# An embedding stage whose text rows are combined group by group, and expert second products with w2 as the fixed operand

## The edit

In the experts the second products take w2 as the fixed operand (128 and then 64 of its columns) and the 256 rows of a tile move. The result is transposed with respect to before, so VectorE adds b2 as a per-partition scalar into a new buffer, TensorE transposes that back (four transposes a tile), and VectorE copies it out. b1 and b2 come in one small load. In the embedding ScalarE masks the base rows tile by tile, VectorE masks the trained rows and adds in one operation per tile, all by groups; rows without a trained entry gather row (id & 255) of train_weight. Cut to its core:

```diff
-                sp.wait_ge(text_done, 1)
-                for g in range(4, len(groups)):
+                for g in words:
+                    sp.wait_ge(text_done, words[g][-1] + 1)
                     store(g)
...
+                def keep_words(g):
+
+                    act.wait_ge(base_in[g], 16 * len(words[g]))
+                    act.wait_ge(text, 22)
+                    for j in words[g]:
+                        act.activation(base[:, j, :], base[:, j, :], ACT.Copy, scale=keep[:, j:j + 1]).then_inc(kept_text, 1)
+
                 for g in range(len(groups)):
+                    if g + 1 in words:
+                        keep_words(g + 1)
...
-                pool.wait_ge(ids_in, 48)
-                for j in range(16):
-                    pool.indirect_dma_start(base[:, j, :], None, d["base_w"],
-                                            bass.IndirectOffsetOnAxis(ids[:, j:j + 1], 0)).then_inc(base_in, 16)
+                pool.wait_ge(ids_in, 16)
+                for g in words:
+                    for j in words[g]:
+                        pool.indirect_dma_start(base[:, j, :], None, d["base_w"],
+                                                bass.IndirectOffsetOnAxis(ids[:, j:j + 1], 0)).then_inc(base_in[g], 16)
                 pool.wait_ge(row_done, 1)
-                for j in range(16):
-                    pool.indirect_dma_start(train[:, j, :], None, d["train_w"],
-                                            bass.IndirectOffsetOnAxis(row[:, j:j + 1], 0)).then_inc(train_in, 16)
-                wide = [P, 16, C]
-                pool.wait_ge(base_in, 256)
-                pool.wait_ge(text, 22)
-                pool.tensor_tensor(base[:, :, :], base[:, :, :], keep[:, :].unsqueeze(2).to_broadcast(wide), ALU.mult).then_inc(kept_text, 1)
-                pool.wait_ge(train_in, 256)
-                pool.tensor_tensor(train[:, :, :], train[:, :, :], mask[:, :].unsqueeze(2).to_broadcast(wide), ALU.mult).then_inc(trained, 1)
...
+                dve.tensor_scalar(other[:, :], ids[:, :], TUNE - 1, None, ALU.bitwise_and).then_inc(spread, 1)
...
+                dve.tensor_tensor(otherf[:, :], otherf[:, :], keep[:, :], ALU.mult).then_inc(spread, 1)
+                dve.wait_ge(spread, 3)
+                dve.tensor_tensor(row[:, :], rowf[:, :], otherf[:, :], ALU.add).then_inc(row_done, 1)
...
-                    elif u == IMAGE_TILES:
-                        dve.wait_ge(kept_text, 1)
-                        dve.wait_ge(trained, 1)
-                        dve.tensor_tensor(emb[:, IMAGE_TILES:ROW_TILES, :], base[:, :, :], train[:, :, :], ALU.add).then_inc(text_done, 1)
...
+                    elif u < CLS:
+                        j, g = u - IMAGE_TILES, u // 4
+                        dve.wait_ge(kept_text, j + 1)
+                        dve.wait_ge(train_in[g], 16 * len(words[g]))
+                        dve.scalar_tensor_tensor(out=emb[:, u, :], in0=train[:, j, :], scalar=mask[:, j:j + 1], in1=base[:, j, :],
+                                                 op0=ALU.mult, op1=ALU.add).then_inc(text_done, 1)
...
+        yt = [m.sb(f"yt{k}", [P, 2, SLOTS]) for k in range(2)]
         y = [m.sb(f"y{k}", [P, SUB, C]) for k in range(2)]
-        ta = m.psum("ta", [P, 512])
-        tc = m.psum("tc", [P, 512])
+        tx = m.psum("tx", [P, 512])
+        ta, tc = tx[:, 0:SLOTS], tx[:, SLOTS:2 * SLOTS]
+        back = m.psum("back", [P, 512])
...
+                    if t > 3:
+                        sp.wait_ge(gelu_done, 6 * t - 18)
+                        sp.wait_ge(yt_done, 2 * t - 6)
+                    sp.dma_start(b12[t % 4][:, :], d["b12"][bass.ds(e, 1)].rearrange("a p s -> (a p) s")).then_inc(b_in[t % 4], 16)
                     if t > 2:
-                        sp.wait_ge(gelu_done, 6 * t - 12)
-                    sp.dma_start(b1[k][:, :], d["b1T"][bass.ds(e, 1)].rearrange("a p s -> (a p) s")).then_inc(b1_in[k], 16)
-                    if t > 2:
-                        sp.wait_ge(y_done, SUB * (t - 2))
+                        sp.wait_ge(down_done, t - 2)
                     sp.dma_start(w2[k][:, :, :], d["w2T"][bass.ds(e, 1)].rearrange("a p s c -> (a p) s c")).then_inc(w2_in[k], 16)
-                    sp.dma_start(b2[k][:, :], d["b2"][bass.ds(e, 1), :].rearrange("a c -> (a c)").partition_broadcast(P)).then_inc(b2_in[k], 16)
...
+                def turned(t):
+
+                    dve.wait_ge(down_done, t + 1)
+                    dve.wait_ge(b_in[t % 4], 16 * (t // 4 + 1))
+                    if t > 1:
+                        dve.wait_ge(back_done, t - 1)
+                    dve.tensor_scalar(yt[t % 2][:, 0, :], down[t % 2][:, 0:SLOTS], b12[t % 4][:, 6:7], None, ALU.add).then_inc(yt_done, 1)
+                    dve.tensor_scalar(yt[t % 2][0:CB, 1, :], down[t % 2][0:CB, SLOTS:2 * SLOTS], b12[t % 4][0:CB, 7:8], None, ALU.add).then_inc(yt_done, 1)
+
                 def result(t):
                     k = t % 2
                     after(dve, stored[k], 16 * SUB * (t // 2))
-                    dve.wait_ge(b2_in[t % 3], 16 * (t // 3 + 1))
-                    for j in range(SUB):
-                        dve.wait_ge(down_done, SUB * t + j + 1)
-                        dve.tensor_tensor(y[k][:, j, :], down[j % 2][:, 0:C], b2[t % 3][:, :], ALU.add).then_inc(y_done, 1)
+                    dve.wait_ge(back_done, t + 1)
+                    dve.tensor_copy(y[k][:, :, :], back[:, 0:SUB * C].rearrange("p (j c) -> p j c", c=C)).then_inc(y_done, SUB)
...
+                    k, o = t % 2, down[t % 2]
                     pe.wait_ge(w2_in[t % 3], 16 * (t // 3 + 1))
                     pe.wait_ge(gelu_done, 6 * t + 6)
+                    if t > 1:
+                        pe.wait_ge(yt_done, 2 * t - 2)
+                    for s in range(6):
+                        pe.matmul(o[:, 0:SLOTS], w2[t % 3][:, s, 0:P], ht[k][:, s, :], start=(s == 0), stop=(s == 5))
+                    for s in range(6):
+                        mm = pe.matmul(o[0:CB, SLOTS:2 * SLOTS], w2[t % 3][:, s, P:C], ht[k][:, s, :], start=(s == 0), stop=(s == 5))
+                    mm.then_inc(down_done, 1)
+
+                def turn_back(t):
+                    k = t % 2
+                    pe.wait_ge(yt_done, 2 * t + 2)
+                    if t > 0:
+                        pe.wait_ge(y_done, SUB * t)
                     for j in range(SUB):
-                        after(pe, y_done, SUB * t + j - 1)
-                        for s in range(6):
-                            mm = pe.matmul(down[j % 2][:, 0:C], ht[k][:, s, P * j:P * j + P], w2[t % 3][:, s, :],
-                                           start=(s == 0), stop=(s == 5))
-                        mm.then_inc(down_done, 1)
+                        pe.transpose(back[:, C * j:C * j + P], yt[k][:, 0, P * j:P * j + P], ident[:, :])
+                        mm = pe.transpose(back[:, C * j + P:C * j + C], yt[k][0:CB, 1, P * j:P * j + P], ident[0:CB, 0:CB])
+                    mm.then_inc(back_done, 1)
...
+                    if t > 1:
+                        turn_back(t - 2)
                 fall(LAST)
+                turn_back(LAST - 1)
+                turn_back(LAST)
```

More of the change, by code:

```diff
@@ L110, in embed @@
         row = m.sb("row", [P, 16], I32)
+        other = m.sb("other", [P, 16], I32)
+        otherf = m.sb("otherf", [P, 16])
         base = m.sb("base", [P, 16, C])
@@ L121, in embed @@
         w_in, place_in, cls_in, ids_in, ident_in = (m.sem(x) for x in ("w_in", "place_in", "cls_in", "ids_in", "ident_in"))
+        tune_in, spread = m.sem("tune_in"), m.sem("spread")
         patch_in = [m.sem(f"patch_in{k}") for k in range(RING)]
@@ L124, in embed @@
         acc_done, emb_done, text_done = m.sem("acc_done"), m.sem("emb_done"), m.sem("text_done")
-        text, kept_text, trained = m.sem("text_step"), m.sem("kept_text"), m.sem("trained")
-        row_done, base_in, train_in, stored = (m.sem(x) for x in ("row_done", "base_in", "train_in", "stored"))
+        text, kept_text = m.sem("text_step"), m.sem("kept_text")
+        row_done, stored = m.sem("row_done"), m.sem("stored")
         stat_done, mv_done, eps_done, inv_done, rstd_done, xn_done, t_done, t_out = (
@@ L132, in embed @@
         CLS = ROW_TILES
+        FIRST_TEXT = IMAGE_TILES // 4
+        words = {g: [u - IMAGE_TILES for u in groups[g] if IMAGE_TILES <= u < CLS] for g in range(FIRST_TEXT, len(groups))}
+        base_in = {g: m.sem(f"base_in{g}") for g in words}
+        train_in = {g: m.sem(f"train_in{g}") for g in words}
         N_STORES = 2 * len(groups) + 3
@@ L184, in _ @@
                 act.dma_start(ids[:, :], d["ids"]).then_inc(ids_in, 16)
-                act.dma_start(tune[:, :], d["tune_ids"].partition_broadcast(P)).then_inc(ids_in, 16)
-                act.dma_start(number[:, :], d["number"]).then_inc(ids_in, 16)
+                act.dma_start(tune[:, :], d["tune_ids"].partition_broadcast(P)).then_inc(tune_in, 16)
```

(84 more changed lines are left out.)

## The program it belongs to

```
text = where(id has a trained row, train_weight[last row with that id], base_weight[id])
h = concat([class token, patches @ W + b] + positions, text)     # 64 x 69 rows of 192
h = h + attention(layernorm(h)); h = h + ffn(layernorm(h))
# inside ffn, on t = the 4416 normed rows, f32, each row routed to its two best of 8 experts:
for e in range(8):
    he = gelu(t @ w1[e].T + b1[e])      # 192 -> 768
    ye = he @ w2[e].T + b2[e]           # 768 -> 192
    out = out + cw[:, e:e + 1] * ye
```

## Baseline

| | |
|---|---|
| median of three runs | 1274.1 us (1268.49 to 1276.87) |
| the profiled execution's own time | 1267.27 us |
| its span | 1265.0 us |
| PE busy | 1052.3 us (83%) |
| DVE busy | 809.3 us (64%) |
| ACT busy | 657.0 us (52%) |
| POOL busy | 528.2 us (42%) |

### Profiler output for the unedited kernel

The page is one execution under the profiler, slowest core; times in us unless marked ns, Lnnn a source line. Parts: engine busy times, 40 slices in busy tenths (PEclk is TensorE's granted clock), DMA queues, the critical chain, the costliest instruction groups (busy, mean ns, idle before and its releaser), DMA issues. The chain is left out here.

```text
span 1265.0 us, 30355 instructions
## 1 busy us (share of the span) xinstructions
PE 1052.3 (83%) x10481; PEld 943.3 (75%) x10481; DVE 809.3 (64%) x2664; ACT 657.0 (52%) x1348; POOL 528.2 (42%) x681
## 2 busy tenths in 40 slices
PE   5755899999997849999999868862999999999980
PEld 5644787777776747888878658751999999999980
DVE  6465477888775964777777648995344444444427
ACT  0133376777663734777777622320665665565530
POOL 5715766666630031222222014344455665566420
PEclk8966899999997968999999967776899999999995
DMA  9933767666651246565666223213798899888839
GB/s 256 190 82 86 150 162 163 164 151 150 140 125 31 92 116 152 135 143 139 139 147 144 57 77 88 72 51 104 215 242 237 250 248 241 236 241 242 233 114 307
DMA packets 114115, 199.57 MB, mean 158 GB/s; under 512 B 27242, under 2 KB 75626, under 8 KB 113836
## 3 DMA queue, kind: packets, MB, share of 16 engines
q1 hardware_dynamic: 103468, 174.64, 54.0%
q0 software_dynamic: 9600, 22.43, 7.7%
q10 hardware_dynamic: 896, 0.57, 0.2%
HBM read 144.24 MB, written 50.97 MB: 154 GB/s over the span
## 5 line engine op out<-in xcount | busy, mean ns | idle before, releaser
L709 DVE TENSOR_REDUCE qkv_w_mt_ps<-qkv_w_s_ps 69x6 f32<-69x414 f32 x256 | 150.8, 590 | 115.8 <-PE qkv_w_s_ps L821 115.8
L1882 PE MATMUL moe_down<-moe_w,moe_ht 128*128 128x192 f32 x1008 | 170.6, 326 | 0.0
L608 ACT ACTIVATE qkv_w_qs<-qkv_w_mt_ps,qkv_w_parity 24x414 fp32r<-24x414 f32 x256 | 139.9, 593 | 51.8 <-PE qkv_w_mt_ps L845 45.4
L821 PE MATMUL qkv_w_s_ps<-qkv_w_ks,qkv_w_qs 96*69 96x140 f32 x1536 | 159.6, 241 | 8.2 <-DMA qkv_w_ks<-parts_scratch 7.6
L1789 ACT ACTIVATE moe_ht<-moe_up,moe_b 128x256 f32<-128x256 f32 x252 | 105.4, 471 | 113.7 <-PE moe_up L1873 111.3
L1882 PEld LDWEIGHTS moe_down<-moe_w,moe_ht 128*128 128x128 f32 x1008 | 162.8, 190 | 0.0
L821 PEld LDWEIGHTS qkv_w_s_ps<-qkv_w_ks,qkv_w_qs 96*69 96x69 f32 x1536 | 121.7, 142 | 36.1 <-DMA qkv_w_ks<-parts_scratch 6.3
L1751 POOL DMA_INDIRECT y_scratch<-moe_y,moe_place x84 | 83.3, 992 | 140.5 <-DVE moe_y L1824 126.0
L1804 DVE TENSOR_TENSOR moe_lo<-moe_raw,moe_hi 128x768 fp32r<-128x768 f32 x42 | 40.3, 960 | 149.3 <-ACT moe_hi L1771 149.3
L625 ACT ACTIVATE qkv_w_pt<-qkv_w_st_ps 69x414 f32<-69x414 f32 x256 | 127.8, 512 | 13.5 <-PE qkv_w_st_ps L854 10.3
L854 PE MATMUL qkv_w_st_ps<-qkv_w_qs,qkv_w_ks 128*69 128x140 f32 x768 | 102.1, 243 | 23.8 <-ACT qkv_w_qs L608 23.8
(11 more groups left out here) (256 smaller groups left out, 2738.7 us busy)
## 6 DMA issues: line engine op xcount, KB each, us to landing
moe_w<-w2T_dram SPq DMA_DIRECT2D x42, 576.0 KB
qkv_w_qs<-parts_scratch SPq DMA_DIRECT2D x192, 105.0 KB, 4.5
qkv_w_ks<-parts_scratch SPq DMA_DIRECT2D x96, 210.0 KB, 5.0
moe_raw<-w1T_dram SPq DMA_DIRECT2D x42, 384.0 KB
moe_raw<-w1T_dram SPq DMA_DIRECT2D x84, 192.0 KB
parts_scratch<-qkv_w_high SPq DMA_DIRECT2D x32, 420.0 KB, 2.5
parts_scratch<-qkv_w_low SPq DMA_DIRECT2D x32, 420.0 KB, 2.9
emb_patch<-patches_dram SPq DMA_DIRECT2D x18, 384.0 KB
```

The source lines that it names most:

```text
L608: act.activation(qs[c % 3][PARTS:PARTS + 2 * HEADS, x, :, PITCH * b:PITCH * b + SEQ], mt_ps[PARTS:PARTS + 2 * HEADS, 0:SEQ].unsqueeze(1).t ...
L709: dve.tensor_reduce(nm[b2][:, 6 * half:6 * half + 6], s_ps[half][0:SEQ, 0:6 * PITCH].rearrange("p (h t) -> p h t", t=PITCH)[:, :, 0:SEQ], ...
L821: mm = pe.matmul(s_ps[half][0:SEQ, PITCH * j:PITCH * j + 2 * PITCH], qs[k][0:PARTS, x, p, PITCH * b:PITCH * b + SEQ], ks_all[k][0:PARTS, a ...
L1882: mm = pe.matmul(down[j % 2][:, 0:C], ht[k][:, s, P * j:P * j + P], w2[t % 3][:, s, :], start=(s == 0), stop=(s == 5))
```

## Forecast, written ahead of the run

The prediction took TensorE, busy 49.92 of 50 us in the experts, as the bound. It summed 1274 + 68 (tiles) + 2 (end) - 7 (embedding) = 1337 us and predicted 1336 us, between 1318 and 1350.

## On the chip

Slower: a run takes 8.0% more time than it did.

The changed kernel takes 1371.8 us (median of four runs, 1369.54 to 1381.87) against 1271.3 us (1267.71 to 1276.87) for the kernel before, run beside it; the ratio is 1.0803, with a 95% interval from 1.0749 to 1.0856. The profiled execution took 1372.32 us, its span is 1370.5 us.

The account below looks back on a forecast made before the run.

Parts of the forecast that it names:

- The main cause: Experts' second products: 24 instructions with 256 moving columns instead of 192 take 5.17 us a tile, 1.29 more.
- The step that failed: Experts: four transposes back add 0.33 us a tile; the 64-wide second half of w2's columns costs as much as the first.
- The end: After the last expert tile: its transposes and copy stand in series, about 2 us more.
- The embedding's gain: Embedding: taking tiles by groups, GpSimd masks gone from beside VectorE and gathers spread, gain 7 us.
- The way to the other side: Second products: 162 ns pays weight loads, 256 columns hide; embedding gains 20 us; about 1268 us; within 1%: 0.04.
- That DMA does not set the pace: Experts: DMA, at a share of 0.88, is close behind TensorE; dropping b2's broadcast frees nothing that sets the pace.

## Review

### Why the direction was right and the size was wrong

The kernel became slower by 100.5 us (1271.3 to 1371.8), and between the profiled executions 96.1 of 105.5 us lie in the loop over the 42 expert tiles. A tile took 7.93 us before and takes 10.45 now: 1.28 us for more moving columns, 0.83 for narrow fixed operands and 0.41 for the transposes back with all else that changed there.

**The main cause, as forecast: more columns move in an engine that was full.** TensorE was busy 49.92 of 50 us in the experts before. The second products were 24 instructions of a tile with 192 moving columns at 162 ns each, 3.88 us; with w2 fixed they are 24 with 256 moving columns. They were forecast at 5.17 us, and with every operand 128 wide they take 2 x 2.59 = 5.18. Moving only 192 of the 256 rows (the last 64 rows of each tile were left out), with everything else kept, took the kernel from 1371.8 to 1315.6 us: 56 us of the 100 that were lost are the moving columns. The half with only 64 of w2's columns fixed costs a full half, as forecast: what a matmul takes is set by the columns that move, not by how much of the array is filled. The Trainium skill says it so too ("TensorE: Matmul & The Clock Gate", section "Step-by-step: what each phase is for": the throughput is purely N cycles, one column in per cycle); the trace agrees in that the time follows the columns, but not in one cycle for each. At 2.4 GHz, the clock granted here, the 162 ns for 192 columns and 216 for 256 are two cycles a column, in each of the two instructions of an f32 product.

**The step that failed: narrow operands were priced as if their loads were hidden.** The prediction said that the four transposes back add two of 0.11 us and two of about 0.06, 0.33 in all, and took the 64-wide second half at the price of a wide one. The four transposes cost 0.92 us, where they take 0.36 with every operand 128x128, and the second products 5.43 instead of 5.18. In a tile a weight load stood beside the matmul before it as long as both were 128x128, and started only with its own matmul wherever the shape changed to or from 64 wide or 64 deep. Made 128x128 throughout, with 64 columns computed twice, the kernel took 1335.75 us, 36 less, and the tile 9.62 us instead of 10.45. Making the transposes alone 128 deep gave back 22 us. Why the load is held back at such a change stays open.

That the kernel in which nothing is narrow takes just the 1336 us of the forecast is in part luck. Its loop is 63.6 us longer than before, where 68 was forecast, what comes behind is 8.2 us longer, where 2 was forecast, its experts start 4.9 us earlier, where 7 was forecast, and the kernel before, run beside it, took 1270.65 us and not 1274.

A sign against that assumption was in the trace of the kernel before, though not its size. Its embedding alternates transposes with 128 and with 64 fixed columns, both with 128 moving columns, at the full clock. Its timeline:

```profile
49.21 0.33 PE L249 MATMUL emb_ta<-emb_ident,emb_xn 128*128 128x128 f32 x1
49.26 0.11 PEld L250 LDWEIGHTS emb_tb<-emb_ident,emb_xn 128*64 128x64 f32 x1
49.37 0.27 PE L250 MATMUL emb_tb<-emb_ident,emb_xn 128*64 128x128 f32 x1
49.49 0.14 PEld L249 LDWEIGHTS emb_ta<-emb_ident,emb_xn 128*128 128x128 f32 x1
49.49 0.33 PE L249 MATMUL emb_ta<-emb_ident,emb_xn 128*128 128x128 f32 x1
...
49.65 0.27 PE L250 MATMUL emb_tb<-emb_ident,emb_xn 128*64 128x128 f32 x1
...
49.76 1.47 PE L241 MATMUL emb_emb_acc<-emb_tok_w,emb_patch 128*128 128x192 f32 x8
```

They step by 0.16, 0.12, 0.16 and 0.11 us, not by 0.11 each. Only the load of the 128x128 operand behind a 64-wide one shares its matmul's start here; the 64-wide one leads by 0.11 us. Priced by these steps, the four transposes would have come to 0.55 us and not to the 0.92 measured; the rows shown have no 64-deep operand beside a 128-deep one. The prediction took its price of a transpose from the experts, where all four are 128x128.

**The end was undersized.** Forecast were 2 us for the last tile's transposes and copy in series. From the start of the last product of rise to the last scatter's start on GpSimd it is 18.3 us (1314.36 to 1332.62) where it was 8.8 (1219.36 to 1228.11). Of these 9.5 us some 3.1 are the longer second products of two tiles and 2.8 the transposes back of three; the rest is the series of addition, transposes, copy and scatter for the last two tiles, which nothing covers any more. The last two tiles' results are ready only 1.9 us apart, so their four scatters stand one behind the other, 1.27 us each, from 1328.79 us on.

**The embedding's gain was smaller than forecast, and its sign isn't shown.** Forecast was a gain of 7 us. Within the stage the last copy starts 5.3 us earlier: the fifth group starts 9.85 us earlier, and the four behind it give back 4.6 us together by VectorE's smaller sums. The kernel before, with the embedding stage of the changed one alone, took 1266.28 against 1270.65 us, ratio 0.9975 (0.9945 to 1.0006), not clear of no change. The part of the gathers of spread rows in it was not tried by itself and stays open.

**The way to the other side was rightly held unlikely.** It supposed that the 162 ns were the price of a weight load, behind which 256 columns would hide too. The step of 0.11 us between transposes with equally large loads spoke against it, though less than the prediction said: those loads last 0.14 us and the ones of the second products 0.19. The kernel with 192 rows moving excludes it: as many loads of the same size, and 1.28 us less a tile. That DMA does not set the pace was nearly right. Its share fell from 0.88 to 0.61 as tiles got longer. But before, at 0.88, ScalarE waited 22 times for the load of w1 in the experts, 14.6 us in all, and eight tiles took 8.1 to 9.1 us in place of the regular 7.93, 3.7 us together; in the changed kernel no such wait shows and no tile is stretched. That the waits made those tiles longer is likely but not shown for each of them. Either way the changed kernel won back some 4 us that were not in the forecast. No run took the load of b2 away alone, so what that by itself is worth stays open.

**The sum.** Forecast: 68 for the tiles, 2 for the end, 7 off for the embedding. By the traces: 41 intervals longer by 96.1 us (2.34 each on average, 2.52 from one regular tile to the other, where 1.6 was forecast), 10.5 behind them, 1.1 off ahead of them; 105.5 us between the two profiled spans, and 100.5 between the medians. The regular tile grew in three steps, each seen as the difference of two kernels: the transposes back, with all else that changed there, 0.41 us (7.93 to 8.34), the moving columns 1.28 (8.34 to 9.62), the narrow operands 0.83 (9.62 to 10.45). The first two come to 1.69, near the 1.6 that was forecast; the third was put at nothing, and without it the kernel took 36 us less, as much as the forecast was short.

### What to carry to other kernels

Where TensorE is full, count moving columns, instruction by instruction, before exchanging the operands: here 24 x 192 became 24 x 256, because 192 columns of w2 fill one and a half fixed operands and are paid as two. Price each matmul by the distance between neighbouring starts in a stretch of the same sequence of shapes, not by that of a uniform one: here alternating shapes exposed loads, and computing 64 columns twice to keep every operand 128x128 was 36 us faster. A step added in series to a pipelined loop is paid once more at its end.

### What the runs showed of the hardware

- In the experts, at a change between 128x128 and a 64-wide or 64-deep fixed operand, the next weight load and its matmul show the same start. Each half of the second products became 0.10 to 0.15 us longer by it (2.69 and 2.74 instead of 2.59). The transposes back stepped by 0.25 and 0.21 us in the changed kernel and by 0.11 with all of them 128x128, although the narrow ones moved only 64 columns. In the embedding's transposes, 128x128 and 64 wide in turn, the step was only 0.05 and 0.01 us longer than 0.11, and only one of the two loads was exposed; so the price depends on more than the change of shape. That the width and depth of the shape, and not the new transposes, are what does it was shown by making them wide; why the load is held back is not shown. The Trainium skill ("TensorE: Matmul & The Clock Gate", section "Step-by-step: what each phase is for") says that loads are pulled ahead of matmuls in flight when the row groups don't conflict or the load goes to the background weight buffer. No run here shows which of the two is lost at such a change.
- The duration of a load did not go by its depth: 137 ns for 64x128 (64 deep) and 138 for 128x128 in the transposes, means of 75 and 76 loads, where the depth differs and the columns don't. With 64 columns in place of 128 it fell, from 190 to 137 ns in the second products. The Trainium skill (the same page, section "LDWEIGHTS (loading the stationary operand)") states that a load's time goes by its columns and not by its depth. The trace agrees on the depth; half the columns took less, but not half the time. What depth changed here was whether the load was hidden. The lines view of the changed kernel, from 900 to 1300 us:

```profile
L1916 PEld LDWEIGHTS moe_down<-moe_ht,moe_w 128*128 128x128 f32 x457 | 83.9, 190 | 9.8
L1918 PEld LDWEIGHTS moe_down<-moe_ht,moe_w 128*64 128x64 f32 x468 | 60.9, 137 | 43.7 <-issue 12.9
...
L1927 PEld LDWEIGHTS moe_back<-all_ident,moe_yt 128*128 128x128 f32 x76 | 10.5, 138 | 17.2 <-issue 14.6
L1928 PEld LDWEIGHTS moe_back<-all_ident,moe_yt 64*128 64x128 f32 x75 | 10.3, 137 | 9.1
```
